# Two scores side by side, the maxima ahead of them, and the second batch's q and k made in the prologue

## What was changed

On TensorE the order in a tile was: score, maximum, score, half of the values, maximum, two scores, half of the values. It becomes: maximum, two scores, maximum, half of the values, two scores, half of the values. The four q and k pieces of batch 1, which were projected and copied in units 1 and 2 of batch 0, are projected in the prologue, between and behind the maximum steps there, into the accumulator bank and the ring banks; the load of batch 1's x comes ahead of the first placing of maxima. The main loop starts when the four pieces are copied.

```diff
+        early = [acc, psum[0], psum[2], psum[1]]
...
-        def piece_of(u, i):
+        def piece_of(b, u, i):
+            if b == 0 and u < 5:
+                return None
             return {1: (0, 1, 2), 2: (None, 3, None), 5: (4, 5, None)}.get(u, (None,) * 3)[i]
...
+            load_x(1)
             place_max(0, 0, 0)
...
-                    if u == 0 and not last:
+                    if u == 0 and not first and not last:
                         load_x(b + 1)
...
             copy_max(0, 0)
+            for j in range(4):
+                copy_piece(1, j, early[j][:, :])
...
             for s in range(2, LEAD):
                 max_pair(0, 1, 1, s)
+                if s % 2 == 1 and s >= 3 and (s - 3) // 2 < 2:
+                    project(1, (s - 3) // 2, early[(s - 3) // 2][:, :])
+            project(1, 2, early[2][:, :])
+            pe.wait_ge(max_copied, 1)
+            project(1, 3, early[3][:, :])
+            pe.wait_ge(piece_copied, PIECES + 4)
...
-                        for h in range(G):
-                            score_tile(b, u, tile, h, last)
-                            if h % 2 == 1:
-                                if tile > 0:
-                                    values(b, unit, u, tile - 1, h // 2)
-                                elif not (first and u == 0):
-                                    values(b, unit - 1, u - 1, NT - 1, h // 2)
-                            if h < 2:
-                                i = 2 * tile + h
-                                ahead, s = 1 + (i + LEAD) // TILES, (i + LEAD) % TILES
-                                if not (last and u + ahead >= UNITS):
-                                    max_pair(b + (u + ahead) // UNITS, unit + ahead, u + ahead, s)
...
+                        ahead_max(0)
+                        score_tile(b, u, tile, 0, last)
+                        score_tile(b, u, tile, 1, last)
+                        ahead_max(1)
+                        values_before(0)
+                        score_tile(b, u, tile, 2, last)
+                        score_tile(b, u, tile, 3, last)
+                        values_before(1)
```

More of the change, by code:

```diff
@@ L427, in batch @@
                             i = PIECE_TILES.index(tile)
-                            if piece_of(u, i) is not None:
-                                copy_piece(b + 1, piece_of(u, i), ring[bank_of(("p", i))][:, :])
+                            if piece_of(b, u, i) is not None:
+                                copy_piece(b + 1, piece_of(b, u, i), ring[bank_of(("p", i))][:, :])
             each_batch(act, batch)
@@ L447, in wait_bank @@
                         continue
-                    if kind == "p" and (piece_of(v, n) is None or (last and u >= back)):
+                    if kind == "p" and (piece_of(b if u >= back else b - 1, v, n) is None or (last and u >= back)):
                         continue
@@ L455, in wait_bank @@
                 else:
-                    pe.wait_ge(piece_copied, (b + (1 if u >= back else 0)) * PIECES + (piece_of(v, n) + 1))
+                    pe.wait_ge(piece_copied, (b + (1 if u >= back else 0)) * PIECES + (piece_of(b if u >= back else b - 1, v, n) + 1))
             def project(n, j, dst):
@@ L536, in batch, with ahead_max, values_before @@
                     for tile in range(NT):
-                        for h in range(G):
-                            score_tile(b, u, tile, h, last)
-                            if h % 2 == 1:
-                                if tile > 0:
-                                    values(b, unit, u, tile - 1, h // 2)
-                                elif not (first and u == 0):
-                                    values(b, unit - 1, u - 1, NT - 1, h // 2)
-                            if h < 2:
-                                i = 2 * tile + h
-                                ahead, s = 1 + (i + LEAD) // TILES, (i + LEAD) % TILES
-                                if not (last and u + ahead >= UNITS):
-                                    max_pair(b + (u + ahead) // UNITS, unit + ahead, u + ahead, s)
+                        def ahead_max(h):
+                            i = 2 * tile + h
+                            ahead, s = 1 + (i + LEAD) // TILES, (i + LEAD) % TILES
+                            if not (last and u + ahead >= UNITS):
+                                max_pair(b + (u + ahead) // UNITS, unit + ahead, u + ahead, s)
+                        def values_before(half):
+                            if tile > 0:
+                                values(b, unit, u, tile - 1, half)
+                            elif not (first and u == 0):
+                                values(b, unit - 1, u - 1, NT - 1, half)
+                        ahead_max(0)
[6 more added lines that the diff above has]
+                        values_before(1)
                         if tile == 4 and not (last and u == UNITS - 1):
@@ L553, in batch @@
                             i = PIECE_TILES.index(tile)
-                            if piece_of(u, i) is not None:
+                            if piece_of(b, u, i) is not None:
                                 wait_bank(("p", i), b, u, last)
-                                project(b + 1, piece_of(u, i), ring[bank_of(("p", i))][:, :])
+                                project(b + 1, piece_of(b, u, i), ring[bank_of(("p", i))][:, :])
             each_batch(pe, batch)
```

## What the kernel has to compute

```python
def body(carry, kv):
    out, m, l = carry
    K_blk, V_blk = kv
    scores = jnp.einsum('bhqd,bhkd->bhqk', Q, K_blk) * SCALE
    M_ij = scores.max(axis=-1, keepdims=True)
    m_new = jnp.maximum(m, M_ij)
    corr = jnp.exp(m - m_new)
    exp_scores = jnp.exp(scores - m_new)
    chunk_sum = exp_scores.sum(axis=-1, keepdims=True)
    l_new = chunk_sum * corr + chunk_sum
    out_new = out * corr + jnp.einsum('bhqk,bhkd->bhqd', exp_scores, V_blk)
    return ((out_new, m_new, l_new), None)
...
Q = split_heads(x @ q_w.T)
K = split_heads(x @ k_w.T)
V = split_heads(x @ v_w.T)
out = _flash_attn(Q, K, V)
```

## Where the time went without the edit

| What | Value |
|---|---|
| Median of three runs | 2706.08 us (2705.48 to 2713.85) |
| Profiled execution: its own time, and its span | 2708.02 us, 2706.2 us |
| PE, DVE, ACT busy in the span | 92%, 68%, 58% |
| 400 to 800 us: PE, DVE, ACT busy | 384.93, 353.38, 318.23 us |
| L324 and L327, DVE, mean of one | 1225 and 1218 ns, 512 each |
| L420, ACT: busy, idle before | 1104.1, 290.8 us (290.2 for PE) |
| Granted PE clock at 20 to 95 us, at 100 to 400 us | 0.50, 1.00 |
| Copy of the sum (L344), DVE, at 619.56 us | 0.68 us |

### Profiler output for the unedited kernel

One profiled execution on the slowest core, in us unless ns is written; L12 is line 12 of the kernel. 1 busy time (PEld: TensorE's weight loads), 2 busy tenths in 40 slices (PEclk: granted clock), 3 DMA queues, 4 the chain that ended last, 5 costly groups with the idle time before them and its releaser, 6 DMA issues. The chain is left out here.

```text
span 2706.2 us, 43634 instructions
## 1 busy us (share of the span) xinstructions
PE 2480.5 (92%) x17032; PEld 1205.1 (45%) x17032; DVE 1828.6 (68%) x3016; ACT 1562.1 (58%) x2929; POOL 296.3 (11%) x449
## 2 busy tenths in 40 slices
PE   5999999999999999999999699999999978976776
PEld 2333333333333333333333245545554556754555
DVE  5788888888888888888898123223223247766776
ACT  1677777777787777787777422222322224433553
POOL 0100100101001001011000001011001000013341
PEclk6799999999999999999999699999999989997998
DMA  6121211301212113012110100000000000000001
GB/s 172 45 81 47 85 37 31 101 22 47 85 45 87 38 31 101 22 47 85 38 24 6 53 24 12 24 24 24 12 24 1 0 1 1 1 1 0 17 16 32
DMA packets 54285, 104.31 MB, mean 39 GB/s; under 512 B 8208, under 2 KB 29872, under 8 KB 51888
## 3 DMA queue, kind: packets, MB, share of 16 engines
q1 hardware_dynamic: 54080, 101.52, 13.2%
HBM read 56.90 MB, written 43.55 MB: 37 GB/s over the span
## 5 line engine op out<-in xcount | busy, mean ns | idle before, releaser
L420 ACT ACTIVATE prob<-bank 128x512 f32<-128x512 f32 x2048 | 1104.1, 595 | 290.8 <-PE bank L491 290.2
L324 DVE TENSOR_REDUCE blk_max<-max_ps 128x2 f32<-128x1024 f32 x512 | 627.0, 1225 | 173.5 <-PE max_ps L481 164.6
L504 PE MATMUL bank<-prob,v_pad 128*32 128x256 f32 x8192 | 665.6, 397 | 35.5 <-DVE oT L344 34.7
L481 PE MATMUL max_ps<-k_stack,q_stack 34*128 34x512 f32 x2048 | 633.8, 483 | 22.4 <-DMA q_stack<-z_scr 12.6
L491 PE MATMUL bank<-q_stack,k_stack 34*128 34x512 f32 x2048 | 625.8, 434 | 16.7
L327 DVE TENSOR_REDUCE blk_max<-max_ps 128x16 f32<-128x1024 f32 x512 | 623.5, 1218 | 9.6 <-PE max_ps L481 5.2
L491 PEld LDWEIGHTS bank<-q_stack,k_stack 34*128 34x128 f32 x2048 | 281.7, 188 | 267.5 <-ACT prob L420 150.1
L481 PEld LDWEIGHTS max_ps<-k_stack,q_stack 34*128 34x128 f32 x2048 | 244.2, 188 | 244.4 <-issue 218.5
L504 PEld LDWEIGHTS bank<-prob,v_pad 128*32 128x32 f32 x8192 | 162.4, 108 | 385.0 <-ACT prob L420 163.4
L726 DVE SCALAR_TENSOR_TENSOR gated<-ring,w_s,silu 128x512 f32<-128x512 f32 x64 | 48.1, 751 | 353.7 <-ACT silu L783 262.6
L773 ACT ACTIVATE hid<-ring,w_g 128x512 f32<-128x512 f32 x128 | 88.0, 687 | 302.7 <-PE ring L840 302.5
(11 more groups left out here) (177 smaller groups left out, 2121.1 us busy)
## 6 DMA issues: line engine op xcount, KB each, us to landing
q_stack<-q_scr SPq DMA_DIRECT2D x64, 256.0 KB
k_stack<-k_scr SPq DMA_DIRECT2D x64, 256.0 KB
q_scr<-X SPq DMA_DIRECT2D x7, 2048.0 KB, 6.9
k_scr<-X SPq DMA_DIRECT2D x14, 1024.0 KB, 10.7
X<-in_xT SPq DMA_DIRECT2D x8, 512.0 KB, 4.8
o_scr<-oT SPq DMA_DIRECT2D x256, 16.0 KB
inv<-r_scr SPq DMA_DIRECT2D x16, 256.0 KB, 3.3
o_in<-o_scr SPq DMA_DIRECT2D x16, 256.0 KB, 3.8
```

Of the source, the lines that this page charges most:

```text
L324: dve.tensor_reduce(blk_max[:, u % 2, heads, q, 0], max_ps[half][:, :].rearrange("p (e k) -> p e k", e=2), AX_X, ALU.max).then_inc(max_tak ...
L420: act.activation(prob[:, tile % 2, h, :], ring[bank_of(("s", tile * G + h))][:, :], ACT.Exp, scale=SCALE0).then_inc(exp_done, 1)
L481: mm = pe.matmul(max_ps[half][:, e * CH:(e + 1) * CH], q_st[g][rows, pair, q0:q0 + P], k_st[g][rows, pair, half * CH:(half + 1) * CH], sta ...
L504: mm = pe.matmul(acc[32 * h:32 * h + 32, cols], v_pad[g % 2][:, tile, h, :], prob[:, tile % 2, h, cols], start=(tile == 0 and half == 0), ...
```

## Expected

The prediction took the attention to be bound by a loop of TensorE and ScalarE, with VectorE no bound yet. It summed 2706 - 45 (step order) - 13 (clock in the prologue) to about 2648 us, between 2605 and 2692.

## Measured

The kernel now needs 0.59% more time.

The changed kernel is a little slower. Nine of its ten executions lie between 2713.33 and 2742.59 us, median 2725.88; the kernel before, in the same comparison, has a median of 2712.21 us over ten. The ratio is 1.0059, with a 95% interval of 1.0038 to 1.008. An execution over 1.5% above the fastest of its kernel, here the tenth with 2769.44 us, is named but left out of medians and ratios.

A forecast was written before the change was run, and what follows sets the result against it.

The forecast's parts named there:

- two projections back to back raise the clock in the prologue: Prologue: ten tiles of 4.3 us become tiles of 2.7 us if the clock rises there; 15 us, counted at 13.
- the move costs nothing in the sum: Prologue and loop: four projections replace as many in the loop; the sum 2706 - 45 - 13 has no cost for this.
- the order brings about 45 us: Main loop: less waiting takes 1.0 us off a 22.29 us unit, VectorE's lag returns some 0.3; about 45 us over 64 units.
- the slow tiles: Three tiles of eight, where the next tile's second score finds its bank unread: 2.7 us forecast, from 2.90 us.
- the wait for the accumulator's copy: Main loop: half of this wait was to go, since the values come later in their tile.
- VectorE's lag takes back 0.3 us per unit: Main loop: VectorE busy nearly all of the unit; its lag, passed on by a maximum heading the in-order queue, returns some 0.3 us.
- the prologue is nearly an exchange: Prologue: its four added projections replace as many in the loop, so nearly no net time.
- The way to the other side: Batch 0: no piece before unit 5, clock at 0.50 until then, VectorE's lag eating most gain: 2730 us; slower had chance 0.10.

## Looking back

### Why the prediction was wrong

The forecast was 2648 us: 45 us gained by the step order and 13 by an earlier rise of TensorE's granted clock, which is given as a share of the full one. Measured were 2725.88, against 2712.21 for the kernel before. The main cause is the clock. The four q and k projections that the change moved into the prologue were, in the kernel before, what the clock rose behind: the first ran at 96.47 us, and by 99 us the clock was 1.00. With them gone from units 1 and 2, TensorE stayed at 0.50, in the traced execution up to 187 us, at 35.6 us per unit instead of 22. With the pieces moved and the old step order kept, the kernel took 2766.16 us, 58 more than before; with the new order and the pieces left where they were, 2676.78, 31 less (in three of five executions; the other two took 2745); and with the whole change plus four unread projections in unit 0, which bring the clock up at 80 us, 2681.5. The 58 and the 31 would add up to 27 us of loss, the whole change lost 14: with the pieces alone the traced rise came at 257 us, not 187.

**That two projections back to back raise the clock in the prologue (13 us gained), and that the move costs nothing in the sum: this step failed.** The last two did run back to back, from 55.09 us, but behind them TensorE idled 0.69 us for ScalarE's copy, and the clock was 0.50 behind it. In the kernel with the pieces moved and the old order kept, it was 1.00 from 60 to 61 us, behind the same projections, and back at 0.50 from 63. In place of 13 us gained, the low clock then lasted longer than before and cost 58 us in that kernel. With the wait of 0.69 us filled by two more projections the clock was up by 60 us and stayed in the traced execution, and the kernel took 2665.49 us, 42 less than the 2707.73 of the kernel before in that comparison; the order alone gained 31 in its own. The gain was there to be had, but the forecast counted it as the likeliest case and did not read what comes behind the projections. (Its ten tiles at 1.6 us are 16 us, not 15; that changes nothing.)

**That the order brings about 45 us: right in direction, too large.** Over the last 59 units (from the fifth turn of the maxima, one per unit, to the last) it brought 24.4 us in the trace; the order alone brought 31 us at the median, but the executions that gave this were not traced. The forecast put the slow tiles, in which the second score finds its PSUM bank unread, at 2.7 us instead of 2.9, 0.6 us in a unit of three such tiles; they stayed at 2.91. It had the second maximum out of the loop between the last scores of a tile and those of the next. But in a slow tile the second score waits for ScalarE, and the maximum now stands behind that score and still ahead of the values, so the loop holds the same steps in another order. The whole gain came from the other term, the wait for the accumulator's copy: the tile with that wait went from 3.11 to 2.66 us, where ordinary tiles have about 2.5. That is two thirds of its excess, where half was forecast.

**That VectorE's lag takes back 0.3 us per unit** is not borne out: the plain unit went from 22.29 to 21.82 us, and what it lacks of the forecast is the gain in the slow tiles. The weight loads of the maximum steps waited longer for VectorE (58.3 us against 25.9 over the whole run), but their matmuls did not (9.2 against 9.8).

**That the prologue is nearly an exchange** was roughly right. The first step of the loop began at 53.35 us before and at 59.55 after, 6.2 us later; the four projections in the loop of the kernel before took 1.96, 1.12, 1.13 and 1.12 us. The kernel with four unread projections, which keeps this prologue, is still 26 us faster than the one before.

**The way to the other side was named and priced**: the clock at 0.50 up to unit 5 and 2730 us, with a chance of 0.10. That is close to what happened, though the rise came with the turn of unit 4's maxima in one trace (2718.0 us) and that of the maxima of unit 8 in another (2769.44 us), and not with a projection. That the number was so near is in part luck: of its two reasons the clock held, and VectorE eating most of the gain did not. The fault was in the weight: the forecast saw that the clock rose at the first projection in the loop, and that the change takes this projection away.

### What to carry to other kernels

Before moving work away from a place, read what TensorE's granted clock does there: the work may be what the clock rises behind, and then its place is worth more than its time. A reorder of an in-order queue should be followed through each kind of tile, since a step that leaves a loop in one kind can stay in it in another. Where work is moved in order to raise the clock, look at what follows it: here filling a wait of 0.69 us in front of the loop with more projections went with 60 us of the time (2725.88 to 2665.49, in two comparisons whose kernels before lie 4.5 us apart). And where the time hangs on such a rise, read more than one execution: with the new order alone three took 2677 to 2684 us and two 2745.

### What the runs showed of the hardware

- **A fully busy TensorE stayed at 0.50 for over a hundred microseconds.** With the pieces in the prologue alone it was busy for all of the 100 us from 100 to 200 us and had 0.50, that is 1.2 GHz, throughout; once risen to 1.00, 2.4 GHz, the clock stayed there through the same steps (from 400 to 1200 us). Traced rises that lasted came with or behind a projection of a q, k or v piece in six kernels and a turn of the maxima in both traces of the whole change (187 and 333 us), never amid scores, maxima and values. Not every such step raised the clock: in the traced execution of the new order alone (2744.64 us) four projections from 97.30 to 147.57 us passed at 0.50.
- **A rise can be lost again while TensorE is busy.** With the pieces in the prologue alone the clock was 1.00 from 60 to 61 us, behind 0.69 us of idle time, and 0.50 from 63 us, while TensorE was busy for 0.98 us or more of each microsecond from 60 on.
- **The rise is not at the same place from run to run.** Nine of ten executions of the changed kernel had mean clocks between 0.933 (2742.59 us) and 0.949 (2713.33 us), and the time follows the clock; those of the kernel before in one comparison mostly had 0.961 to 0.964. The Trainium skill, in "TensorE: Matmul & The Clock Gate", Part 1 (the HAM clock gate), says that the default state is throttled and activity releases it, and that the extent of the slow start varies between runs of one kernel. That it varies, the spread here bears out. The same part of the Trainium skill puts the penalty of the slow start under 1% of a typical span. Here it differs: with the pieces in the prologue alone the later rise cost 58 us, 2.1% of 2708.09, and the measurement decides.
